# Expert rows weighted as they leave PSUM, map load on GpSimd, an earlier expert part and a tail shared with GpSimd

### What is the reference?

```python
def attn(xn):                       # xn: (4, 8192, 1024), 16 heads of 64, 4096 keys
    q = relu(xn @ Wq.T + bq); k = relu(keys @ Wk.T + bk); v = relu(values @ Wv.T + bv)
    a = softmax(q k^T / 8) v        # per head
    a = transpose(a, (0, 1, 3, 2)).reshape(xn.shape)
    return a + xn

def ffn(xn):                        # 8 experts, F = 4096
    logits = xn @ Wr.T + br
    top_v, top_i = top_k(logits, 2); top_w = softmax(top_v)
    o_e = relu(xn @ W1[e].T + b1[e]) @ W2[e].T + b2[e]
    return layer_norm(xn + sum over the two experts of top_w * o_e, gamma, beta)

xn = layernorm(x)
y = x + attn(xn) * silu(ffn(xn))
```

### Which lines change?

The router's two weights are written beside the token number into the map, so each expert output row gets its weight when it leaves PSUM, in a second VectorE operation on the output tile, and the tail adds the two gathered rows unweighted on GpSimd ("po"). The last addition, of x, goes to GpSimd too ("px"); the gate's factor 0.5 moves into the attention scale. ScalarE's scaled copy of x ("xs") goes; VectorE reads x itself. The map load moves from SyncE to GpSimd, behind "gate_w", which waits for all casts. The expert part begins at unit 1360 instead of 1440 and ends at unit 1796 instead of 1748. The tail's tiles have rings of five depths instead of six each, and its plan of steps is spread over the units by 26 instead of 31, so that more steps stand behind the last unit. Router work keeps off the first three units of each group, and "ae" comes ahead of the work that rides on its unit.

```diff
-U_MOE = 1440
-U_TAIL = 1748
+U_MOE = 1360
+U_TAIL = 1796
-NF = 6
+NO1, NO2, NX, NLU, NS = 7, 8, 7, 4, 4
     def at(n, *ev):
+        if ev[0] in ("lb", "lg") and n % 32 < 3:
+            n += 3 - n % 32
-    at(RT + 120, "ml")
+        top = n + 1 if two else n
+        if top >= 33 and (top - 33) % 32 == 0:
+            ends((top - 33) // 32)
         flush()
         for ev in ride.get(n, []):
             EV.append(ev)
-        top = n + 1 if two else n
-        if top >= 33 and (top - 33) % 32 == 0:
-            ends((top - 33) // 32)
-        after(1, "sta", k)
+        after(2, "sta", k)
-        if n == U_MOE - 40:
+        if n == U_MOE - 44:
             put("gate_w")
+            put("ml")
...
+        if 0 <= i < 32:
+            out += [(0, ("FA", i, 0)), (2, ("FA", i, 1)), (4, ("FA", i, 2)), (6, ("FA", i, 3)), (7, ("pw", i))]
+        if 0 <= i - 1 < 32:
+            out += [(1, ("FB", i - 1, 0)), (3, ("FB", i - 1, 1)), (4, ("th", i - 1)), (4, ("fls", i - 1))]
         if 0 <= i - 2 < 32:
+            out += [(5, ("FC", i - 2, 0)), (7, ("FC", i - 2, 1)), (9, ("px", i - 2)), (9.5, ("fst", i - 2))]
         if i + 1 < 32:
-            out.append((2, ("xs", i + 1)))
+            out.append((8, ("po", i + 1)))
...
-    fper = (NU - n + 0.0) / 31
+    fper = (NU - n + 0.0) / 26
...
                     for idx, tw in ((sl1, tw1), (sl2, tw2)):
                         c_sct.bump(g.indirect_dma_start(
                             out=d_map, out_offset=bass.IndirectOffsetOnAxis(ap=idx[:, i:i + 1], axis=0),
-                            in_=cTok[:, i:i + 1], in_offset=None), 16)
+                            in_=tw[:, 2 * i:2 * i + 2], in_offset=None), 16)
+                elif kind == "ml":
+                    g.wait_ge(c_sct.h, 16 * 64)
+                    c_ml.bump(g.dma_start(
+                        out=mpx[:, 0:8 * NPAIR].rearrange("p (x s) -> p x s", s=8),
+                        in_=d_map[0:512 * NPAIR].rearrange("(x p s) c -> p x (s c)", p=128, s=4)), 16)
+                    c_ml.bump(g.dma_start(
+                        out=mpx[:, 8 * NPAIR:].rearrange("p (x s) -> p x s", s=4),
+                        in_=d_map[512 * NPAIR:].rearrange("(x p s) c -> p x (s c)", p=128, s=2)), 16)
...
+                elif kind == "po":
+                    i = ev[1]
+                    g.wait_ge(c_fg[i % NO1].h, 32 * (i // NO1 + 1))
+                    t_po.bump(g.tensor_tensor(fO1[i % NO1][:], fO1[i % NO1][:], fO2[i % NO2][:], ALU.add), 1)
+                elif kind == "px":
+                    i = ev[1]
+                    g.wait_ge(t_g.h, 2 * i + 2)
+                    g.wait_ge(c_fx[i % NX].h, 16 * (i // NX + 1))
+                    t_ok.bump(g.tensor_tensor(fO2[i % NO2][:], fO2[i % NO2][:], fX[i % NX][:], ALU.add), 1)
...
-                elif kind == "xs":
...
+                    col2 = 2 * (BLK[x][1] // 128 + st) + 1
+                    v.wait_ge(f_e.h, m + 1)
+                    if n == 0:
+                        v.wait_ge(c_ml.h, 32)
+                    f_o.bump(v.tensor_scalar(oS[n % 3][:], oS[n % 3][:],
+                                             mpx[:].bitcast(F32)[:, col2:col2 + 1], None, ALU.mult), 1)
...
-                        t_u.bump(v.scalar_tensor_tensor(out=fU[b][:], in0=fO1[b][:], scalar=rw1[:, i:i + 1],
-                                                        in1=fU[b][:], op0=ALU.mult, op1=ALU.add), 1)
+                        t_u.bump(v.scalar_tensor_tensor(out=u[:], in0=fX[i % NX][:], scalar=rsL[:, i:i + 1],
+                                                        in1=fO1[i % NO1][:], op0=ALU.mult, op1=ALU.add), 1)
                     elif j == 1:
-                        v.wait_ge(t_u.h, 2 * i + 1)
-                        t_u.bump(v.scalar_tensor_tensor(out=fU[b][:], in0=fO2[b][:], scalar=rw2[:, i:i + 1],
-                                                        in1=fU[b][:], op0=ALU.mult, op1=ALU.add), 1)
...
-                    else:
-                        v.wait_ge(t_g.h, 2 * i + 2)
-                        t_ok.bump(v.scalar_tensor_tensor(out=fO2[b][:], in0=fO2[b][:], scalar=0.5,
-                                                         in1=fX[b][:], op0=ALU.mult, op1=ALU.add), 1)
```

More of the change, by code:

```diff
@@ L27 @@
 NCAST = 128
-U_MOE = 1440
-U_TAIL = 1748
+U_MOE = 1360
+U_TAIL = 1796
 NAX = 8
 NLX = 4
+NXB = 4
 CAST_A = 100
-NF = 6
+NCF = 4
+NO1, NO2, NX, NLU, NS = 7, 8, 7, 4, 4
 K_EPS, K_MH, K_8E, K_256, K_2J, K_IO, K_JP, K_P = 0, 1, 2, 10, 26, 34, 49, 57
@@ L135, in steps @@
             i = 4 * G + j
-            at(b + j, "bn", i)
-            at(b + 8 + j, "xn", i)
+            at(b + 3 + j, "bn", i)
+            at(b + 11 + j, "xn", i)
+            if i < 32:
+                at(b + 12 + j, "stx", i)
             if i + NAX < 64:
[L139 to L145, removed]
+                at(b + 13 + j, "ldx", i + NAX)
+            at(b + 16 + 2 * j, "tr", i)
+            at(b + 24 + 2 * j, "q", G, j)
+        at(b + 8, "rsg", G)
+        at(b + 37, "stq", G)
     for i in range(32):
@@ L274, in ftick @@
         out = []
+        if 0 <= i < 32:
+            out += [(0, ("FA", i, 0)), (2, ("FA", i, 1)), (4, ("FA", i, 2)), (6, ("FA", i, 3)), (7, ("pw", i))]
+        if 0 <= i - 1 < 32:
+            out += [(1, ("FB", i - 1, 0)), (3, ("FB", i - 1, 1)), (4, ("th", i - 1)), (4, ("fls", i - 1))]
         if 0 <= i - 2 < 32:
-            out.append((1, ("th", i - 2)))
-            out.append((1, ("fls", i - 2)))
+            out += [(5, ("FC", i - 2, 0)), (7, ("FC", i - 2, 1)), (9, ("px", i - 2)), (9.5, ("fst", i - 2))]
         if i + 1 < 32:
-            out.append((2, ("xs", i + 1)))
-        if 0 <= i < 32:
-            out += [(0, ("FA", i, 0)), (1, ("FA", i, 1)), (2, ("FA", i, 2)), (3, ("pw", i))]
+            out.append((8, ("po", i + 1)))
         if i + 3 < 32:
[L283 to L288, removed]
+            out += [(8.5, ("flx", i + 3)), (9.2, ("fg", i + 3))]
         return sorted(out, key=lambda p: p[0])
@@ L293, in steps @@
         put("flx", i)
-    put("xs", 0)
-    fper = (NU - n + 0.0) / 31
+    put("po", 0)
+    fper = (NU - n + 0.0) / 26
     plan = []
@@ L377, in build_program @@
     d_w2b = DT("w2b", [E * 1024, 4096], BF16, kind="Internal").ap()
-    d_map = DT("map", [NSLOT, 1], I32, kind="Internal").ap()
+    d_map = DT("map", [NSLOT, 2], I32, kind="Internal").ap()
     d_o = DT("o", [NSLOT, D], F32, kind="Internal").ap()
@@ L394, in build_program @@
     cOnB = at("cOnB", [128, 128], BF16, o); o += 256
-    cTok = at("cTok", [128, 32], I32, o); o += 128
-    mpx = at("mpx", [128, NSLOT // 128], I32, o); o += 320
+    tw1 = at("tw1", [128, 64], I32, o); o += 256
+    tw2 = at("tw2", [128, 64], I32, o); o += 256
+    mpx = at("mpx", [128, NSLOT // 64], I32, o); o += 640
     cKc = at("cKc", [128, NKC], F32, o); o += 256
@@ L441, in build_program @@
     cWv = at("cWv", [128, 4096], BF16, a + 8 * KB)
-    lgX = [at(f"lgX{i}", [128, 1024], F32, a + 4 * KB * i) for i in range(NLX)]; a += 16 * KB
+    lgX = [at(f"lgX{i}", [128, 1024], F32, a + 4 * KB * i) for i in range(NLX)]; a += 4 * KB * NLX
     aX = [at(f"aX{i}", [128, 1024], F32, a + 4 * KB * i) for i in range(NAX)]
@@ L448, in build_program @@
     junk = at("junk", [128, 1024], BF16, a); a += 2 * KB
-    xnb = [at(f"xnb{i}", [128, 1024], BF16, a + 2 * KB * i) for i in range(4)]; a += 8 * KB
+    xnb = [at(f"xnb{i}", [128, 1024], BF16, a + 2 * KB * i) for i in range(NXB)]; a += 2 * KB * NXB
     xnT = at("xnT", [128, 4096], BF16, a); a += 8 * KB
@@ L467, in build_program @@
     a = o_rest
[L468 to L472, removed]
+    fO1 = [at(f"fO1_{i}", [128, 1024], F32, a + 4 * KB * i) for i in range(NO1)]; a += 4 * KB * NO1
+    fO2 = [at(f"fO2_{i}", [128, 1024], F32, a + 4 * KB * i) for i in range(NO2)]; a += 4 * KB * NO2
+    fX = [at(f"fX_{i}", [128, 1024], F32, a + 4 * KB * i) for i in range(NX)]; a += 4 * KB * NX
+    fU = [at(f"fU_{i}", [128, 1024], F32, a + 4 * KB * i) for i in range(NLU)]; a += 4 * KB * NLU
+    fS = [at(f"fS_{i}", [128, 1024], F32, a + 4 * KB * i) for i in range(NS)]; a += 4 * KB * NS
     cGam = at("cGam", [128, 1024], F32, a); a += 4 * KB
@@ L518, in own, with stored @@
             return i // 8, i % 8
+        def stored(q, lim):
+            return 16 * len(range(q, lim, NXB))
         @blk.sync
@@ L603, in _ @@
                     if j == 0:
-                        for q in range(4):
-                            s.wait_ge(c_xs[q].h, 32 * (hp + 1))
+                        for q in range(NXB):
+                            s.wait_ge(c_xs[q].h, stored(q, 8 * (hp + 1)))
                     for hh in range(2):
@@ L620, in _ @@
                     T, base, _t = BLK[x]
-                    s.wait_ge(f_e.h, mi[("m2", x, dh, st)] + 1)
+                    s.wait_ge(f_o.h, n + 1)
                     c_o[n % 3].bump(s.dma_start(
@@ L632, in _ @@
                     i = ev[1]
-                    if i >= NF:
-                        s.wait_ge(c_out[i % NF].h, 16 * (i // NF))
```

(111 more changed lines are left out.)

58 lines of the change are left out of this document (19 added, 39 removed).

### What did one profiled run look like?

The page is one execution under the profiler, slowest core; times in us unless marked ns, Lnnn a source line. Parts: engine busy times, 40 slices in busy tenths (PEclk is TensorE's granted clock), DMA queues, the critical chain, the costliest instruction groups (busy, mean ns, idle before and its releaser), DMA issues.

```text
span 5189.6 us, 66376 instructions; the slowest of 8 cores (5098.5 to 5189.6 us)
## 1 busy us (share of the span) xinstructions
PE 4428.8 (85%) x22290; PEld 1863.8 (36%) x22290; DVE 1779.4 (34%) x2751; ACT 2042.1 (39%) x2309; POOL 825.5 (16%) x876
## 2 busy tenths in 40 slices
PE   5978899999009899989999999999899899988874
PEld 2322332222002222444444444454444444553221
DVE  1255777651000000222222322323322223224897
ACT  1555677999009899211111111111111111113985
POOL 0000000000310100121121121121211211222331
PEclk8988999999559999999999999999999999999997
DMA  9999999999789800375575665755765756786885
GB/s 180 158 165 167 162 163 132 134 121 114 78 68 116 170 13 16 129 236 191 192 259 190 221 228 188 238 200 189 242 208 199 241 194 204 233 262 224 263 262 178
DMA packets 271712, 924.40 MB, mean 178 GB/s; under 512 B 38896, under 2 KB 51616, under 8 KB 215584
## 3 DMA queue, kind: packets, MB, share of 16 engines
q0 software_dynamic: 160960, 675.81, 57.0%
q1 hardware_dynamic: 110432, 244.33, 15.9%
HBM read 967.69 MB, written 240.72 MB: 233 GB/s over the span
## 4 chain that ended last, share of the span: by engine, by line
PE 54%; DMA 19%; another core or an unknown queue 12%; DVE 5%; issue 4%; POOL 2%; ACT 2%; SPq 1%; DVEq 0%; ACTq 0%; POOLq 0%
PE pM L909 20%; PE pM L891 19%; PE pAv L790 8%; DMA w2b<-w 7%; PE pS L777 5%; DMA w1b<-w 4%; DMA W<-w1b,wix 4%; ACT ex L961 1%; POOL map L681 1%; DMA W<-w2b,wix 1%; SPq L578 1%; PE pS L812 1%; PE pS L829 1%; DMA aX<-x 1%
## 5 line engine op out<-in xcount | busy, mean ns | idle before, releaser
L961 ACT ACTIVATE ex<-pS 128x1024 bf16<-128x1024 f32 x2048 | 1932.5, 1072 | 2910.8 <-PE pS L777 2833.8
L790 PE MATMUL pAv<-ex,VA 128*65 128x512 bf16 x4096 | 1293.3, 402 | 365.4 <-DVE asm L1222 364.8
L891 PE MATMUL pM<-xT,W 128*128 128x256 bf16 (+1 forms) x6912 | 1156.2, 328 | 127.1 <-DMA W<-w1b,wix 63.4
L909 PE MATMUL pM<-W,hT 128*128 128x512 bf16 x4992 | 1098.0, 379 | 7.4 <-DMA W<-w2b,wix 5.8
L891 PEld LDWEIGHTS pM<-xT,W 128*128 128x128 bf16 x6912 | 672.0, 100 | 604.0 <-issue 149.9
L777 PE MATMUL pS<-bQ,KT 64*128 64x512 bf16 x4096 | 797.4, 393 | 94.0 <-ACT ex L961 82.4
L1254 DVE TENSOR_SCALAR hT<-pM,cB 128x256 bf16<-128x256 f32 (+1 forms) x864 | 518.4, 602 | 822.2 <-PE pM L891 738.8
L909 PEld LDWEIGHTS pM<-W,hT 128*128 128x128 bf16 x4992 | 485.2, 98 | 593.0 <-issue 12.3
L790 PEld LDWEIGHTS pAv<-ex,VA 128*65 128x65 bf16 x4096 | 309.3, 111 | 898.1 <-issue 866.8
L777 PEld LDWEIGHTS pS<-bQ,KT 64*128 64x128 bf16 x4096 | 220.2, 93 | 892.5 <-issue 886.8
L1263 DVE TENSOR_TENSOR oS<-pM,cB 128x512 f32<-128x512 f32 x156 | 107.9, 692 | 1038.6 <-PE pM L909 1032.2
(11 more groups left out here) (123 smaller groups left out, 1441.6 us busy)
## 6 DMA issues: line engine op xcount, KB each, us to landing
w1b<-w POOLq DMA_DIRECT2D x64, 1024.0 KB, 43.1
w2b<-w POOLq DMA_DIRECT2D x64, 1024.0 KB
o<-oS SPq DMA_DIRECT2D x156, 256.0 KB
aX<-x SPq DMA_DIRECT2D x64, 512.0 KB, 33.8
lgX<-x SPq DMA_DIRECT2D x32, 512.0 KB, 27.4
bnc<-asm SPq DMA_DIRECT2D x64, 256.0 KB
sRd<-rd SPq DMA_DIRECT2D x64, 256.0 KB
sA<-bnc SPq DMA_DIRECT2D x32, 512.0 KB
```

The lines of the kernel that those rows point to most:

```text
L790: inst = t.matmul(pAv[hh][0:65, :], VA[hp][:, c0:c0 + 65], ex[n % 4][:, 512 * hh:512 * hh + 512], start=(u == 0), stop=(u == 31))
L891: inst = t.matmul(pM[b][:, 0:T], W1[w % 4][:, ((f % 4) * 8 + dc) * 128:((f % 4) * 8 + dc + 1) * 128], xT[:, dc * 512:dc * 512 + T], start= ...
L909: inst = t.matmul(pM[b][:], hT[:, f * 512 + st * 128:f * 512 + (st + 1) * 128], W2[w % 6][:, fc * 512:(fc + 1) * 512], start=(f == 0), sto ...
L961: b_ex.bump(s.activation(ex[n % 4][:], pS[n % 2][:], AF.Exp, scale=0.125), 1)
```

### What were the times without the change?

| what | us |
|---|---|
| time before, median of 3 runs | 5189.11 (5153.45 to 5454.86) |
| profiled execution, its own time | 5191.19 |
| span of its slowest core (core 3); of all cores | 5189.6; 5098.5 to 5189.6 |
| busy on core 3: TensorE, VectorE, ScalarE, GpSimd | 4428.8, 1779.4, 2042.1, 825.5 |
| 1400 to 1560 us: TensorE busy | 0.00 of 160 |
| 2000 to 4200 us: TensorE busy | 2085.18 of 2200 |
| 4900 to 5000 us: VectorE, ScalarE busy | 92.10, 91.02 of 100 |

### Did it help?

Faster: a run takes 3.2% less time than it did.

The changed kernel took 5004.4 us (median of 4 runs, 5003.3 to 5008.9) against 5176.7 us before (median of 3 runs, 5153.5 to 5189.1); the ratio of the means is 0.9676, 95% interval 0.9633 to 0.9718. That is 3.2% faster. 4950 us had been forecast, with a range of 4870 to 5060. Executions in which one of the chip's two dies (cores 0 to 3 and 4 to 7) ran at a lower granted clock are left out of all these times; where only such a one was profiled, the rows are of a core on the other die.

A forecast was written before the change was run, and what follows sets the result against it. SyncE's queue, held by the map load, and VectorE's work in the tail were taken to bound the kernel. Experts starting near 1860 us, their stage ending near 4600 us and a 350 us tail gave 4950 us, range 4870 to 5060.

The forecast's parts named there:

- main cause: At unit 896: with the map load moved from SyncE's queue to GpSimd, TensorE's idle of 266.6 us goes.
- The new wait in front of the experts: Before the expert part: TensorE waits about 110 us for casts and following loads; experts start near 1860 us, 237 us earlier.
- the 90 us: Behind the last cast at 1770.1 us: map load, 10 MB of first weights and token gathers take 90 us.
- The move of units: Expert stage: 436 units instead of 308; 128 more add 97 us, less a little that fills the last blocks' weight waits.
- The tail: After the expert stage: two operations less cut VectorE's 12.5 us a tile to 10; 280 plus 70 us make 350 us.
- its rival: Tail: GpSimd's full-tile additions stretch VectorE's operations to twice their length; tail 620 us, end 5220 us; no separate chance given.

### Why the prediction came out right, and which terms were off

The forecast was 4950 us, and 5004 was measured, inside its range. Its main cause was right. Its sum was off by 54 us only because an error of 110 us in the tail was partly cancelled by one of 51 us, of the opposite sign, in front of the experts: that the number came out so near is in part luck.

**The main cause: a queue that stood still.** In the kernel before, SyncE's load of the routing map waited 240.6 us for scatters that GpSimd issued only behind 100 weight casts. SyncE's later stores of attention results stood behind that load, so VectorE could not reuse its staging tile and TensorE stood idle for 266.6 us. The forecast took this idle as the gain. With nothing but the map load moved to GpSimd, the old kernel took 4963 and 5005 us against 5138 to 5161, the gain of the whole change. With nothing but the map load put back, the changed kernel took 5182 us with an idle of 245.6 us. The earlier expert part, the weights applied at the PSUM exit, the new order of steps and the tail shared with GpSimd together brought no gain on top that these runs show. That the shared tail took back what others of them won is shown for the tail alone (below); the earlier expert part and the weights at the PSUM exit were not tried by themselves.

**The new wait in front of the experts was forecast as too long.** The forecast said that the idle can't be won in full, because all casts must end first, at about 1770 us, and that map load, 10 MB of first weights and token gathers take 90 us behind them, so that experts start at 1860 us. The mechanism was right and one size wrong, the 90 us. On the slowest core the casts ended at 1764.0 us and the experts began at 1808.65, 45 us later, as soon as the tokens, which were gathered last, were in; TensorE waited 60 us, not 110. The weights did not come later than that: 12.5 MB in all had landed by 1812 us, when the DMA engines fell idle. The trace of the kernel before had shown the same gathers done 46 us after the last cast. This put the forecast 51 us too late.

In the profiled run the wait bound only cores 4 to 7, the slowest among them, where TensorE waited 60 to 75 us for the tokens. On cores 0 to 3 it never waited for them: there it lost 61 to 77 us up to 1830 us in short pauses under GpSimd's scatters and gathers, which the forecast did not know of, and the experts began at 1814 to 1828 us, against 1797 to 1814 on the other four.

**The move of units was sized about right.** 128 more attention units in the expert part were forecast at 97 us, a little less by the weight waits that they fill, and cost 82.5 us between the two slowest cores and 81 us on the mean of the eight, about 0.64 us each. Ahead of the experts the units from 896 to 1440 had taken 0.987 us each, so the move wins where TensorE reaches the experts without a wait. On the slowest core it did not: 80 more units ahead of the experts would have taken 79 us, 60 of them inside the wait, and spared 51 us behind it, so by this estimate the earlier begin cost that core some 30 us. No run tried it alone.

**The tail was forecast as too short.** The forecast took two operations off VectorE's 12.5 us a tile, which left 10, counted GpSimd's work as free, and came to 350 us; 459.6 were measured, against 445.0 before. This put the forecast 110 us too early, and the step that failed is that GpSimd's additions cost VectorE nothing. It said in its rival that they might stretch VectorE's operations to twice their length, for a tail of 620 us; a stretch is what happened, to one operation in most tiles. A tile took 12.30 us: 7.25 us of VectorE's own work, 2.98 us of waiting for GpSimd's sum of the expert rows, which stood behind GpSimd's power in program order, and 2.06 us in which the first operation stood still beside GpSimd's addition of x. With the sum issued earlier the wait was gone, but the sum stretched another VectorE operation to 3.25 us, and a tile took 11.56 us. With x alone added on VectorE it took 11.30 us, as VectorE's addition of x held up GpSimd's sum and VectorE then waited 2.44 us for it. With both additions on VectorE a tile took 9.65 us, the tail 399.0 us and the kernel 4950 us. So sharing the tile cost 2.65 us a tile, where it was to save 2.5 us. The forecast was also too high in one thing: VectorE's own work is 7.25 us a tile and not 10. Part of that is the new order of steps, by which the same seven full-tile operations take 9.65 us instead of the 11.19 of a tile before without attention work; the 12.5 us held attention work and waits as well.

In the rows read here, the two engines do not advance a full-tile operation with two tile operands at the same time. Where VectorE starts second, it ends 1.08 to 1.10 us after GpSimd's has ended; where GpSimd starts second, it ends 2.19 to 2.20 us after VectorE's has ended; and the first runs at its usual length. The Trainium skill, page "SBUF — State Buffer", section "SBUF: two separate sides", calls the pair of ports that the two engines share "an exclusive lock, not a bandwidth split", taken for the whole instruction, among others by a VectorE operation with two SBUF inputs against a GpSimd one that reads SBUF. The traces here agree: 3.14, 3.30 and 3.36 us beside GpSimd's additions, 1.2 to 1.3 us alone.

In the sum: 1808.7 + 2733.4 + 459.6 = 5001.7 us, against 1860 + 2740 + 350 = 4950 forecast.

### What carries over to other kernels?

Where one engine's queue issues both a load that waits for something far away and stores that a pipeline needs, look for the load's place in program order: its wait becomes the pipeline's wait. Before the freed time is counted as gain, look for the next thing that must be ready at the same place (here the casts, and the gathers behind them), and price it by a row in which the same transfers land: here 46 us, where 90 had been assumed.

Work moved from VectorE to GpSimd is priced with both engines' operations in one column where they have two tile operands each, and with the round trip that the move adds. Here two additions of 1.2 us on VectorE became 5.0 us of waiting and standing still. And look at the order on one engine: alternating operations of different tiles took a tile from 11.19 to 9.65 us, by rows of two kernels that differ in more than that.

### What did the runs show of the hardware that was not expected?

GpSimd's addition of two 128x1024 float32 tiles took 2.33 us undisturbed, VectorE's 1.22 us. The Trainium skill, page "GPSIMD Engine Reference", section "Elementwise — side-by-side cycle accounting", has 1.96 times for 2048 elements; these rows give 1.91 times. The sharing works both ways: a GpSimd addition that started 0.24 us behind VectorE's ran 3.18 us.

While GpSimd issued the 64 map scatters (1380 to 1460 us), TensorE paused five to seven times for 6 to 14 us on some cores, put down to nothing that the profile shows. After the change, core 3 lost 60.3 us from 1380 to 1500 us, a short pause included:

```profile
PE pS L792 <- issue: 60.3, 7, 10.1
```

Core 6 lost 7.9 us there and waited 60 us for its gathers later; core 3 lost another 16.2 us from 1740 to 1830 us, while its gathers were issued, did not wait for them and began its experts at 1825.0 us, 16 us behind core 6. In each of the six profiled executions in which TensorE had work at that time, the four cores of one die lost 51 to 84 us so and the four of the other at most 17; it was cores 0 to 3 here and cores 4 to 7 in the other five. Before, TensorE stood idle during the scatters, so it could not show. Where these pauses come from was not tried.
